# Another order of the steps of a pair of heads in the causal attention stage

### What is the reference?

```python
xn = _layernorm(x, axis=-1)
q = jnp.einsum('bsd,hed->bhse', xn, wq)
k = jnp.einsum('bsd,hed->bhse', xn, wk)
v = jnp.einsum('bsd,hed->bhse', xn, wv)
scores = jnp.einsum('bhse,bhte->bhst', q, k) / scale
scores = jnp.where(causal_mask, NEG, scores)
weights = jax.nn.softmax(scores, axis=-1)
heads = jnp.einsum('bhst,bhte->bhse', weights, v)
x = x + concat(heads) @ wo.T + ...   # a second branch, and then the second layer
```

### What was edited?

The three lists of steps are put in other orders; every list keeps the same steps, and the code of the steps, their waits and the buffers stay as they are. GpSimd's order is not a list and stays.

```diff
-    TENSOR = """S00 S10 T62- Q0+ T63- S20 T70- S30 T71- T72- S40 T73- K0+ T00 V10- T10 T20 S41 S50 Q1+ T21 V11- T30
-        S51 K1+ S60 V12- S61 T31 T40 O0- S70 T41 W0+ T42 S71 T50 V00 W1+ T51 V01 T52 V02 O1- T60 T61"""
-    SCALAR = """X60- X61- E00 X62- E10 X63- Qh0+ X70- E20 X71- X72- E30 X73- X00 Kh0+ E40 X10 Qd0+ E41 Qh1+ X20 F4
-        E50 F5 E51 Kh1+ X21 E60 X30 X31 X40 Qd1+ E61 X41 Vo0+ H1- E70 X42 F6 X50 E71 Vo1+ F7 X51 X52 H0"""
-    VECTOR = """M00 M10 C0 M20 Ql0+ C1 C2 M30 M40 Kl0+ M41 C3 M50 Ql1+ C4 M51 M60 C5 Kl1+ M61 A0- M70 M71 C6 C7 A1-"""
+    TENSOR = """S00 S10 T62- T63- Q0+ S20 T70- T71- S30 T72- T73- S40 T00 K0+ V10- T10 S41 T20 Q1+ S50 V11- S51 K1+ T21 T30 S60 V12- S61 T31 T40 T41 O0- S70 S71 T42 W0+ V00 V01 V02 T50 W1+ T51 T52 O1- T60 T61"""
+    SCALAR = """X60- X61- E00 X62- X63- E10 X70- X71- Qh0+ E20 X72- E30 X73- X00 Kh0+ E40 Qd0+ Qh1+ X10 F4 E41 X20 E50 X21 X30 F5 E51 Kh1+ E60 X31 X40 E61 Qd1+ X41 H1- F6 E70 Vo0+ X42 E71 X50 Vo1+ F7 X51 X52 H0"""
+    VECTOR = """M00 M10 M20 C0 C1 M30 Ql0+ M40 C2 Kl0+ M41 C3 M50 Ql1+ C4 M51 M60 C5 M61 Kl1+ A0- M70 M71 C6 C7 A1-"""
```

### What does the profiler show before the change?

The page is one execution under the profiler, slowest core; times in us unless marked ns, Lnnn a source line. Parts: engine busy times, 40 slices in busy tenths (PEclk is TensorE's granted clock), DMA queues, the critical chain, the costliest instruction groups (busy, mean ns, idle before and its releaser), DMA issues. The chain is left out here.

```text
span 1406.8 us, 33829 instructions; the slowest of 8 cores (1399.3 to 1406.8 us)
## 1 busy us (share of the span) xinstructions
PE 1282.1 (91%) x12884; PEld 984.5 (70%) x12884; DVE 1057.7 (75%) x1761; ACT 1088.4 (77%) x2096; POOL 821.0 (58%) x821
## 2 busy tenths in 40 slices
PE   3799999998599999999999999999999999479987
PEld 1555656564378788878887888788878887367867
DVE  3576666664688888888888888888888886458885
ACT  4788898885378888888888888888888887259984
POOL 3244444444967666667666667666666663147653
PEclk9899999999799999999999999999999999679998
DMA  4000000000722243234323432343233221310000
GB/s 137 6 7 8 8 9 8 3 3 2 167 61 62 62 106 76 62 77 107 76 65 75 109 81 62 80 112 77 67 74 71 62 62 32 117 45 1 2 1 4
DMA packets 214702, 79.05 MB, mean 56 GB/s; under 512 B 206736, under 2 KB 211088, under 8 KB 213392
## 3 DMA queue, kind: packets, MB, share of 16 engines
q1 hardware_dynamic: 214544, 76.90, 22.2%
HBM read 26.40 MB, written 0.13 MB: 19 GB/s over the span
## 5 line engine op out<-in xcount | busy, mean ns | idle before, releaser
L1291 POOL TENSOR_TENSOR b_t<-b_t 128x1024 f32<-128x1024 f32 x96 | 227.6, 2371 | 209.5 <-DVE b_t L1166 209.5
L541 POOL TENSOR_TENSOR a_prob<-a_prob,a_scale 128x1024 f32<-128x1024 f32 (+2 forms) x96 | 139.0, 1468 | 183.5 <-DVE a_scale L613 107.2
L1322 POOL TENSOR_TENSOR b_hat<-b_t,b_rn 128x1024 f32<-128x1024 f32 x96 | 180.8, 1905 | 3.8
L875 PE MATMUL b_psC<-ident,b_hat 128*128 128x128 f32 x768 | 115.3, 279 | 17.7 <-DVE b_hid L1230 6.6
L1019 ACT ACTIVATE b_KT<-b_psC 64x512 f32<-64x512 f32 x192 | 113.2, 590 | 21.8 <-PE b_psC L875 20.4
L585 DVE TENSOR_REDUCE a_nmax<-a_psS 128x2 f32<-128x1024 f32 (+2 forms) x96 | 91.2, 956 | 47.8 <-PE a_psS L397 38.8
L1004 ACT ACTIVATE b_probT<-b_psC 128x512 f32<-128x512 f32 x192 | 111.3, 593 | 13.1 <-PE b_psC L875 12.5
L875 PE MATMUL b_psC<-ident,b_prob 128*128 128x128 f32 x768 | 115.4, 278 | 5.0 <-ACT b_hid L1082 3.7
L488 ACT ACTIVATE a_prob<-a_psS,a_nmax 128x512 f32<-128x512 f32 (+2 forms) x192 | 110.2, 585 | 12.0 <-DVE a_nmax L585 11.2
L875 PEld LDWEIGHTS b_psC<-ident,b_hat 128*128 128x128 f32 x768 | 89.2, 142 | 39.5 <-issue 23.4
L875 PEld LDWEIGHTS b_psC<-ident,b_prob 128*128 128x128 f32 x768 | 86.8, 140 | 30.5 <-issue 14.0
(11 more groups left out here) (258 smaller groups left out, 3580.9 us busy)
## 6 DMA issues: line engine op xcount, KB each, us to landing
b_win<-b_v SPq DMA_DIRECT2D x288, 128.0 KB, 3.0
b_win<-b_v SPq DMA_DIRECT2D x192, 64.0 KB, 2.6
b_w_raw<-in_b_wqkv SPq DMA_DIRECT2D x5, 1536.0 KB, 7.4
b_wo<-in_b_wo SPq DMA_DIRECT2D x6, 512.0 KB, 3.9
l_w_gu<-in_e_gate_up SPq DMA_DIRECT2D x1, 2304.0 KB, 17.4
b_w<-in_b_w SPq DMA_DIRECT2D x6, 341.0 KB, 3.5
b_w_raw<-in_b_wqkv SPq DMA_DIRECT2D x3, 512.0 KB, 7.3
l_w<-in_c_wqkv SPq DMA_DIRECT2D x1, 1536.0 KB, 10.3
```

The lines of the kernel that those rows point to most:

```text
L541: nc.gpsimd.tensor_tensor(x, x, spread(scale[:, i % 2, c, :], 2, n), ALU.mult).then_inc(norm_done, 1)
L875: last = nc.tensor.transpose(dst[:, j * P:(j + 1) * P], src(j), m.ident[:, :])
L1291: nc.gpsimd.tensor_tensor(t1[:, x, :], t1[:, x, :], t2[:, x, :], ALU.add).then_inc(add_done, 1)
L1322: nc.gpsimd.tensor_tensor(hat[:, u, 1 - x, :].rearrange("p (hp e f) -> p e hp f", e=2, f=DH), t1[:, x, :].rearrange("p (e hp f) -> p e hp ...
```

### What were the times without the change?

| what | value |
|---|---|
| time, median of 3 | 1404.93 us (1403.74 to 1407.99) |
| profiled execution | 1408.57 us, span of its slowest core 1406.8 us |
| PE busy | 1282.1 us, 91% of the span |
| ACT busy | 1088.4 us, 77% |
| DVE busy | 1057.7 us, 75% |
| POOL busy | 821.0 us, 58% |
| 95 to 130 us, inside the stage | PE 32.28, ACT 30.37, DVE 23.18, POOL 16.80 us busy of 35.00, clock 1.00 |

### What happened to the run time?

New time over old: 0.9963, so close to no change.

| | before | after |
|---|---|---|
| time, median of 5 | 1405.06 us (1403.74 to 1408.03) | 1400.83 us (1400.54 to 1401.26) |
| ratio to before | | 0.9963 (0.9951 to 0.9975) |
| profiled execution | 1408.57 us, span 1406.8 us | 1400.73 us, span 1398.9 us |
| PE busy | 1282.1 us, 91% | 1278.9 us, 91% |
| ACT busy | 1088.4 us, 77% | 1091.5 us, 78% |

A forecast was written before the change was run, and what follows sets the result against it. The prediction took TensorE to set the pace, with only its waits able to change: 1.6 us saved less 0.7 us cost is 0.9 us a pair, about 7 us over eight pairs, so 1405 - 7 = 1398 us, between 1387 and 1409.

The forecast's parts named there:

- TensorE's work stays and only waits can go or come: On TensorE, each pair: no instruction added or removed, so only its 2.48 us of waits per pair could change.
- the grouped value steps: On TensorE: V00 to V02 no longer stand between transposes, which gives back some of the longer score waits; no separate size.
- The 1.20 and 0.39 us at T40 and T31 vanish: TensorE's transpose waits: copies X21 and X30 ahead of F5 on ScalarE remove them, about 1.6 us a pair.
- S40, the scores that need the exponential E20, waits 1.2 us in place of 0.5: On TensorE: with Qh0 after X71 on ScalarE, S40 waits about 1.2 us instead of 0.5.
- E30 no longer waits: On ScalarE: E30 stops waiting for M30, as C2 moves behind it, giving some time back; no separate size.
- S51, the scores that need E41, wait about 1 us behind Qd0 and Qh1: On TensorE: Qd0 and Qh1 run ahead of E41 on ScalarE, so S51 waits about 1 us, before none.
- The sum: Per pair: 1.6 us saved less 0.7 us cost gives 0.9 us, about 7 us over eight pairs.
- 0.7 us net cost: Per pair: longer waits of S40 and S51, less some time coming back, taken as 0.7 us.
- The rival: Qd0 and Qh1 ahead of E41 starve S51 and transposes: about 1 us a pair worse, 1413 us; slower by over 0.3%: 0.20.
- the late maximum: On VectorE: an unfinished maximum makes ScalarE stand 2.75 us at F5, with copies X21 and X30 queued behind.

### Why was the prediction right, and where it was not?

Forecast were 1398 us in a range of 1387 to 1409 and faster by over 0.3% as the likeliest case; measured were 1400.83 us, 0.37% less than before. The direction and the range hold, the size is 4.2 us where 7 were forecast, and the main reason was another. That the forecast came near is luck: it counted only waits, and the waits of a steady pair grew by 0.32 us, which alone would have made the kernel slower. (In the lists S is scores, T a transpose, X its copy out of PSUM, V values, O the output projection, E and F exponentials, M a maximum, Qh, Qd and Kh, Kl the parts of queries and keys; the digits are tile and part.)

**The main cause.** The changed kernel is faster because TensorE spends less time of its own (outside its waits) on the same steps: 34.70 us a pair in place of 35.70. The new list lets steps of one kind follow each other (V00 V01 V02; T62 T63, T70 T71, T72 T73, T51 T52), and a run of one kind is cheaper than the same steps with others between them: the 16 value matmuls took 2.61 us in three parts and 2.31 in one. Its waits did not fall, they went from 3.00 to 3.32 us a pair. Over the whole stage TensorE's busy time went from 280.49 to 274.46 us and its idle time from 29.24 to 29.98. With the three value steps spread again and all else as changed, the pair was 0.57 us longer with the same waits, which is 4.6 us over eight pairs, and the kernel took 1408.97 us, ratio to before 1.0010 (0.9993 to 1.0026): the gain was gone. (The other 3.5 us of that loss fit two more falls of TensorE's clock on each core, 1.6 us each.) That shows 0.57 of the 1.00 us; for the rest (0.28 us in the projections of queries and keys, about 0.1 in the transposes, 0.1 in the projections of values and outputs, less 0.05 by which the scores grew) the cause is argued from the rows, no run isolated it. Nor did one isolate the first pair, where 2.5 of the stage's 5.3 us were gained and where, unlike later, the idle time fell too (10.14 to 8.49 us) and the mean granted clock rose from 0.90 to 0.96.

**"TensorE's work stays and only waits can go or come": wrong.** This is the step that failed. The instructions stay, their time does not: it fell by 1.00 us a pair. The rows for it were in the trace of before: the three parts in which the value steps of one half ran there cost 1.01 + 0.80 + 0.80 = 2.61 us, and the same sixteen matmuls for the other half, in one run, 2.31 us. The prediction named the grouped value steps, but only as a relief for the transposes between them.

**The 1.20 and 0.39 us at T40 and T31 vanish: right for these rows, wrong for the time.** They were to vanish because ScalarE makes the copies X21 and X30 before its wait at the small exponential F5. Both waits are gone, and ScalarE waits 0.85 us at F5 where it waited 2.75. But T41 waits 0.63 us and the output projection right behind it 1.45 us, 2.08 us together where 1.59 were saved. The new VectorE order puts the maximum M61 ahead of Kl1, the lower part of the keys, and the output projection needs the shared projection bank that Kl1 empties. The prediction did not follow that swap. With Kl1 alone put ahead of M61 again the kernel took 1390.68 us, ratio 0.9881 (0.9866 to 0.9896), and a pair 36.76 us instead of 38.04; some 1.6 of these 10 us are a fall of the clock that then stayed away. With the two copies X21 and X30 alone put back to their old place the pair took 38.04 us, the same as with them early: under the wait for Kl1 the gain that the prediction counted on is worth nothing in a steady pair.

**S40, the scores that need the exponential E20, waits 1.2 us in place of 0.5: right.** It waits 1.23 us. With Qh0 put ahead of the copies X70 and X71 again it waits 0.49 us, and the pair is 0.59 us shorter. **E30 no longer waits: right**, it follows the copy ahead of it without a gap, where ScalarE had stood 0.86 us.

**S51, the scores that need E41, wait about 1 us behind Qd0 and Qh1: did not happen.** E41 ends at 126.57 + 0.20 = 126.77 us and S51 starts at 126.82, right behind the value step V11, without a listed wait. TensorE has the projection Q1, S50 and V11 (1.94 us) to do in between.

**The sum.** 0.9 us a pair were forecast, 1.6 us of waits saved less 0.7 us net cost. Of the six waits of a pair before (3.00 us; the forecast listed four, 2.48 us, and left out 0.27 at T30 and 0.25 at T51) five are gone, 2.50 us, and S40's 0.50 grew by 0.73; the new ones of 0.63 and 1.45 us make the balance 0.3 us more, not 0.9 less. The 0.7 us took in a wait of S51 that did not come and had no term for the one of the output projection, which did. The pair got shorter by 0.66 us in the three pairs in which ScalarE also copies weights of the next stage and by 0.24 in the pairs behind them. Before, these copies made a pair 0.45 us longer, after, 0.03. One fall of TensorE's clock to its lower level in the pairs behind the first takes 1.6 us back on each core; in the kernel before only one core of eight had one there.

**The rival.** It had Qd0 and Qh1 starve S51 and the transposes, for 1413 us. By the rows the changed kernel escapes it because TensorE's list moved the transpose T21 behind S51, and T21 does not wait there. With TensorE's old list and the new ones of the other two engines, T21 waited 2.00 us for its copy, and the kernel took 1454.29 us. The mechanism was real, and larger than priced, as the clock went down as well (0.50 in the 2 us behind one wait of 2.68 us).

### What carries over to other kernels?

When steps are put in another order on an engine, price the order itself: take from the trace what the same steps cost in one run and in parts, before adding up waits. For every step that moves back on a helper engine ask who needs its output buffer emptied, not only who reads its result: here one swap of two VectorE steps cost 10 us, more than twice what the whole change gained. Lists that wait for each other are one change: TensorE's new list alone was 16 us slower than before and the other two alone 48 us, so a test of one half says little on the whole.

### What did the hardware show that was not expected?

- **A small VectorE step waits for GpSimd.** `a_least` writes 2 numbers a partition and takes 0.16 us elsewhere; at 129.02 us it took 1.23 us, until 130.25. GpSimd's row from 128.34 to 130.80 is two multiplications, and the first of them, 1.89 us long, ended at 130.23. The next small step, `a_diff`, took 0.54 us and ended at 130.82, with the second. The maximum ahead of them, which reads PSUM, took its 0.69 us inside the same stretch. The Trainium skill, "SBUF — State Buffer", section "SBUF: two separate sides", says that of a VectorE operation with two SBUF inputs and a GpSimd operation that reads SBUF the one that starts first holds the shared ports for its whole instruction and the other stands still; the trace agrees, with 1.23 us for a step of 0.16. So of the 2.75 us that F5 waited before, some 1.4 us were these two steps (1.23 + 0.54 us there too, less 0.16 + 0.16), and only the rest the late maximum that the prediction blamed. The new wait for Kl1 holds such a stretch too: the `a_diff` ahead of it took 0.89 us and ended at 135.76, and GpSimd's row from 132.84 ended at 135.74.
- **Waits of 0.63 and 1.45 us close to each other can take the clock down.** On every core of the changed kernel it fell once in the pairs behind the first, right behind the wait for Kl1, for about 1.6 us of lost time, and not at the same pair on every core, though the waits are the same in every pair; without that wait, in the kernel that took 1390.68 us, it stayed at 1.00 from 60 to 320 us on all eight. With the same two waits and the value steps spread it fell three times on each core. In the kernel before it fell on one core of eight, behind waits of 0.39 and 1.20 us (0.57 from 178 to 182 us on core 7).
